# A mixture-of-experts dispatch that goes out in four batches of tokens, with two chunks of the shared expert behind the expert loop

## The edit

Each expert gets a region of fixed place in the DRAM table (4096 + 128 rows), so a row's slot needs only the number of earlier rows of the same expert. Routing goes in four batches of 8 tiles: after each batch, matmuls of the one-hot rows give the ranks, a running count carries over to the next, and the 16 scatters of that batch can start. A table computed later (`rowtab`) tells the expert loop where each of its tiles lies; 79 tiles are run in place of 80. The 80 fills of the slot table become 16 spare tiles, and 16 more, one behind each expert's last row.

The gate is taken apart by linearity: the product with x is made before the mask is there, the product with the context rides as 16 more columns of the gather, and the centred weights take the mean out; the norm's factor is applied to the logits. Every row of x2 is staged once in its own buffer (before: twice, in a ring of six). An id is kept in the row with the first slot, and the loop finds whether a row is the first or second copy by comparing. Shared chunks 0 to 5 are made before the expert loop, 6 and 7 behind it (`EARLY` 6, before 8); their second product uses other PSUM banks.

```diff
-SLOT_TILES = 80
-SLOTS = SLOT_TILES * P
-ROW = D + 1
+SLOT_TILES = (2 * TOK + E * (P - 1)) // P
+SPARE_TILES = 16
+RG = TOK + P
+ROW = D + 2
 WD = D + 2
+XW = D + E
 DUMP = 2 * TOK
 BIG = 1e30
 EPS = 1e-5
 ROUND = 1.5 * 2.0 ** 23
-STAGES = 6
+GT = 8
+EARLY = 6
...
-            for n in range(SLOT_TILES):
-                sp.dma_start(slot_rows[n * P:(n + 1) * P, :], fill[:, :]).then_inc(filled, 16)
+            for n in range(SPARE_TILES):
+                sp.dma_start(slot_rows[E * RG + n * P:E * RG + (n + 1) * P, :], fill[:, :]).then_inc(spare_filled, 16)
...
+            sp.wait_ge(fill_rows_ready, 1)
+            for e in range(E):
+                sp.reg_load(sp_row[e % 4], fill_row[0:1, e:e + 1])
+                at = sp.snap(sp_row[e % 4], min_val=e * RG, max_val=e * RG + TOK)
+                sp.dma_start(slot_rows[bass.ds(at, P), :], fill[:, :]).then_inc(filled, 16)
+
+            sp.wait_ge(h_ready, 2 * 4)
+            sp.dma_start(b2[:, :, 0:D], be2.partition_broadcast(P)).then_inc(biases_loaded, 16)
+
+            def load_slots(i, u):
+                sp.reg_load(sp_row[u], rowtab[0:1, bass.ds(4 * i + u, 1)])
+                at = sp.snap(sp_row[u], min_val=0, max_val=E * RG + (SPARE_TILES - 1) * P)
+                sp.dma_start(xs[:, u, :], slot_rows[bass.ds(at, P), :]).then_inc(xs_loaded[u], 16)
+
+            def load_later(i, u):
+                sp.wait_ge(x_turned, 4 * i + u - 3)
+                sp.wait_ge(id_copied, 4 * i + u - 3)
+                load_slots(i, u)
+
             sp.wait_ge(etab_ready, 1)
-            sp.dma_start(b2[:, :, 0:D], be2.partition_broadcast(P)).then_inc(biases_loaded, 16)
-
-            def load_slots(i, u):
-
-                sp.dma_start(xs[:, u, :], slot_rows[bass.ds((4 * i + u) * P, P), :]).then_inc(xs_loaded[u], 16)
-
-            for u in range(STAGES):
-                sp.wait_ge(scattered[u], 2 * 16 * len(range(u, TILES, STAGES)))
+            sp.wait_ge(spare_filled, 16 * SPARE_TILES)
+            sp.wait_ge(filled, 16 * E)
+            sp.wait_ge(scattered, 16 * 2 * TILES)
             for u in range(4):
                 load_slots(0, u)
             with sp.Fori(1, SLOT_TILES // 4) as i:
                 for u in range(4):
-
-                    sp.wait_ge(x_turned, 4 * i + u - 3)
-                    sp.wait_ge(id_copied, 4 * i + u - 3)
-                    load_slots(i, u)
+                    load_later(i, u)
+            for u in range(SLOT_TILES % 4):
...
-            pool.wait_ge(filled, 16 * SLOT_TILES)
...
-                if T % HT == 0:
-                    pool.wait_ge(routed, T // HT + 1)
+                pool.wait_ge(routed, T // GT + 1)
                 pool.wait_ge(staged, T + 1)
                 for w in range(2):
                     pool.indirect_dma_start(
                         out=slot_rows, out_offset=bass.IndirectOffsetOnAxis(ap=slot[:, w, T:T + 1], axis=0),
-                        in_=stage[:, T % STAGES, w, :], in_offset=None).then_inc(scattered[T % STAGES], 16)
+                        in_=stage[:, T, :], in_offset=None).then_inc(scattered, 16)
+
...
+            act.wait_ge(ctx_gated, 1)
+            act.wait_ge(split_step, 5)
+            act.activation(ctx_sb[:, :, 0:E], psQ, ACT.Copy, scale=-0.5).then_inc(ctx_gate_read, 1)
+            for n in range(8):
+                act.wait_ge(nat_turned, n + 1)
+                if n >= 2:
+                    act.wait_ge(x_gated, n - 1)
+                for c in range(KC):
+                    ins = act.activation(xT[:, n % 2, c, :, :], psT[n % 2][c][:, :, :], ACT.Copy)
+                ins.then_inc(nat_copied, 1)
+            act.wait_ge(x_gated, 8)
+            act.activation(xk[:, :, D:XW], psL, ACT.Copy).then_inc(x_gate_ready, 1)
...
+                act.activation(stage[:, T, 0:D], xk[:, T, 0:D], ACT.Identity, scale=sm[:, 1, T:T + 1],
+                               bias=sm[:, 4, T:T + 1]).then_inc(staged, 1)
+
+            def exponentials(g):
+                act.wait_ge(shifted, g + 1)
+                act.activation(orig[:, GT * g:GT * g + GT, :], t1[:, :, :], ACT.Exp).then_inc(expd, 1)
+
...
+            for g in range(TILES // GT):
+                s = slice(GT * g, GT * g + GT)
+                act.wait_ge(var2_ready, g + 1)
+                act.activation(sm[:, 3, s], sm[:, 2, s], ACT.Ln).then_inc(log2_ready, 1)
+                act.wait_ge(log2_ready, g + 1)
+                act.activation(sm[:, 1, s], sm[:, 3, s], ACT.Exp, scale=-0.5).then_inc(std2_ready, 1)
+                exponentials(g)
+                for pair in range(GT // 2):
+                    stage_tile(GT * g + 2 * pair)
+                    if pair:
+                        turned2(GT // 2 * g + pair - 1)
+                    stage_tile(GT * g + 2 * pair + 1)
+                turned2(GT // 2 * g + GT // 2 - 1)
+                if g:
+                    for m in range(MS):
+                        shared_silu_half(g - 1, m)
+                    if g < TILES // GT - 1:
+                        act.preload_act_table_set("natural_log_exp_and_others")
+            for g in range(TILES // GT - 1, EARLY):
                 for m in range(MS):
-                    shared_silu_half(g, m)
-            for g in range(2, EARLY):
-                for m in range(MS):
-                    for T in staged_by(2 * g + m):
-                        stage_tile(T)
...
+            def ranks(g):
+                pe.wait_ge(oh_ready, g + 1)
+                out_ = psR[:, GT * g:GT * g + GT, :]
+                pe.matmul(out_, before[:, :], ohb[:, GT * g:GT * g + GT, :], start=True, stop=False)
+                pe.matmul(out_, onesb[:, :], base_e[:, :].unsqueeze(1).to_broadcast([P, GT, E]), start=False, stop=False)
+                if g:
+                    pe.matmul(out_, onesb[:, :], prevb[:, g, :].unsqueeze(1).to_broadcast([P, GT, E]),
+                              start=False, stop=False)
+                for t in range(GT - 1):
+                    later = GT - 1 - t
+                    mm = pe.matmul(psR[:, GT * g + t + 1:GT * g + GT, :], onesb[:, :],
+                                   ohb[:, GT * g + t, :].unsqueeze(1).to_broadcast([P, later, E]),
+                                   start=False, stop=(t == GT - 2))
+                mm.then_inc(ranked, 1)
+
+            def shared_h(g, m):
+                if g:
+                    if m == 0:
+                        pe.wait_ge(act_ready, 2 * g - 1)
+                    else:
+                        pe.wait_ge(z_used, 2 * g)
+                else:
+                    pe.wait_ge(maskT_ready, B)
+                    pe.wait_ge(maskT_act, B)
+                for w, ps_ in ((sw1, psT[m][0]), (sw3, psT[m][1])):
+                    for c in range(KC):
+                        mm = pe.matmul(ps_[:, :, :].rearrange("p a b -> p (a b)"), w[:, c, m * P:(m + 1) * P],
...
+            for T in range(GT):
+                gather(T)
+            for T in range(GT, GT + 4):
+                gather(T)
+            turn2(0)
+            turn2(1)
+            gather(GT + 4)
+            gather(GT + 5)
+            turn2(2)
+            turn2(3)
+            gather(GT + 6)
+            ranks(0)
+            gather(GT + 7)
+            for g in range(1, TILES // GT):
+                n = GT * (g + 1)
+                more = n < TILES
+                if more:
+                    gather(n)
+                    gather(n + 1)
+                pe.wait_ge(x2T_ready, 2 * g)
+                shared_h(g - 1, 0)
+                if more:
+                    gather(n + 2)
+                    gather(n + 3)
+                turn2(4 * g)
+                turn2(4 * g + 1)
+                if g >= 2:
+                    shared_z(g - 2)
+                if more:
+                    gather(n + 4)
+                    gather(n + 5)
+                turn2(4 * g + 2)
+                turn2(4 * g + 3)
+                ranks(g)
+                if more:
+                    gather(n + 6)
+                    gather(n + 7)
+                shared_h(g - 1, 1)
+            pe.wait_ge(totals_ready, 1)
+            pe.wait_ge(x2_ready, TILES)
+            pe.matmul(psN, onesb[:, :], prevb[:, TILES // GT, :], start=True, stop=True).then_inc(counted, 1)
+            pe.wait_ge(x2T_ready, TILES // 2)
+            for g in range(TILES // GT - 1, EARLY):
+                shared_h(g, 0)
                 shared_z(g - 1)
+                shared_h(g, 1)
             shared_z(EARLY - 1)
...
+            def x2_stats(T):
+                dve.wait_ge(x2_ready, T + 1)
+                return dve.bn_stats(stats[:, T, :], xk[:, T, 0:D])
+
+            def take(*Ts):
+                for T in Ts:
+                    if T >= TILES:
+                        continue
+                    dve.wait_ge(gathered, T + 1)
+                    dve.tensor_tensor(xk[:, T, :], psC[T % 2][:, 0:XW], xk[:, T, :], ALU.add).then_inc(x2_ready, 1)
+                    if T % GT:
+                        x2_stats(T - 1)
...
+            def select(g):
```

(137 more changed lines are left out.)

516 lines of the change are left out of this document (218 added, 298 removed).

## The program it belongs to

```python
x = x + xattn_ref(ctx_1024, layernorm(x))       # DTW alignment of 77 context rows to 1024 rows; not touched
x = x + ffn_ref(layernorm(x), gate_w, gate_b, We1, be1, We2, be2, We3, be3, ws1, bs1, ws2, bs2, ws3, bs3)

def _gate(xf, gate_w, gate_b):                   # E = 16 experts in G = 4 groups, TOPK_G = 2, TOPK = 2
    scores = softmax(xf @ gate_w.T)
    orig = scores
    scores = scores + gate_b
    sg = scores.reshape(T, G, E // G)
    group_scores = jax.lax.top_k(sg, 2)[0].sum(-1)
    _, gidx = jax.lax.top_k(group_scores, TOPK_G)
    keep = jax.nn.one_hot(gidx, G).sum(axis=1) > 0
    scores = jnp.where(keep[:, :, None], sg, -jnp.inf).reshape(T, E)
    _, idx = jax.lax.top_k(scores, TOPK)
    return jnp.take_along_axis(orig, idx, axis=1), idx

combine = (one_hot(idx, E) * weights[..., None]).sum(1)
h1 = einsum('td,edi->tei', xf, We1) + be1        # T = 4096 tokens, D = 256, I = 128
h3 = einsum('td,edi->tei', xf, We3) + be3
yo = einsum('tei,eid->ted', silu(h1) * h3, We2) + be2
y = einsum('te,ted->td', combine, yo)
z = silu(xf @ ws1 + bs1) * (xf @ ws3 + bs3) @ ws2 + bs2   # two shared experts, 256 wide
return y + z
```

## The kernel as it stood

| what | value |
|---|---|
| time before, median of 3 runs | 533.05 us (532.87 to 533.08) |
| the profiled execution: its own time / its span | 534.39 us / 532.6 us |
| mean granted TensorE clock of that execution | 0.792 |
| busy: PE, DVE, ACT, POOL | 308.2, 369.0, 180.5, 163.5 us |
| POOL scatters of rows (L473): count, busy, mean, idle before them | 64, 64.3 us, 1005 ns, 55.6 us |
| granted clock and PE busy, 240 to 255 us | 0.83, 8.05 of 15 us |
| granted clock and PE busy, 255 to 270 us | 0.83, 13.96 of 15 us |
| granted clock and PE busy, 300 to 315 us | 1.00, 15.00 of 15 us |
| PE, DVE busy, 400 to 430 us (expert loop) | 29.98, 19.33 of 30 us |
| PE, DVE busy, 512 to 533 us (tail) | 0.00, 17.10 of 21 us |
| expert loop: first rows landed / last product ends | 356.4 / 494.0 us |

### One profiled run, no edit

The page is one execution under the profiler, slowest core; times in us unless marked ns, Lnnn a source line. Parts: engine busy times, 40 slices in busy tenths (PEclk is TensorE's granted clock), DMA queues, the critical chain, the costliest instruction groups (busy, mean ns, idle before and its releaser), DMA issues.

```text
span 532.6 us, 10075 instructions
## 1 busy us (share of the span) xinstructions
PE 308.2 (58%) x2103; PEld 222.7 (42%) x2105; DVE 369.0 (69%) x2025; ACT 180.5 (34%) x455; POOL 163.5 (31%) x186
## 2 busy tenths in 40 slices
PE   5770000000000787985878999639999999999000
PEld 4660000000000454532334655428988888888000
DVE  4839999999999268578694344325666666666397
ACT  3454000000000014657124755305666666666000
POOL 8000000000000002210067777733655555555200
PEclk9885555555555767998799999878999999999655
DMA  8302898999990300000027222233554444442599
GB/s 331 149 3 71 254 304 197 185 184 199 201 310 10 92 0 2 0 1 0 1 70 258 105 103 100 99 109 103 158 156 151 152 150 122 156 143 89 203 388 354
DMA packets 54961, 75.37 MB, mean 142 GB/s; under 512 B 11206, under 2 KB 45324, under 8 KB 53263
## 3 DMA queue, kind: packets, MB, share of 16 engines
q1 hardware_dynamic: 47983, 58.15, 39.5%
q0 software_dynamic: 6912, 16.83, 8.9%
q10 hardware_dynamic: 32, 0.02, 0.0%
HBM read 39.42 MB, written 37.64 MB: 145 GB/s over the span
## 4 chain that ended last, share of the span: by engine, by line
DVE 40%; PE 34%; POOL 9%; DMA 8%; issue 5%; ACT 3%; SPq 0%; DVEq 0%; POOLq 0%; ACTq 0%
PE psT L850 14%; POOL slot_rows L473 9%; PE psT L860 7%; DVE xk L1278 5%; PE psD L840 3%; DVE V L1042 3%; DMA slot_rows<-stage,slot 3%; DVE R L1010 3%; DVE A L1048 3%; DVE M L1016 3%; DVE F L1008 2%; DVE mask L1038 2%; PE psT L748 2%; PE psC L738 2%; DVE M L1006 2%
## 5 line engine op out<-in xcount | busy, mean ns | idle before, releaser
L481 POOL DMA_INDIRECT results<-ys,idx x80 | 78.8, 986 | 65.5 <-issue 36.5
L850 PE MATMUL psT<-xsT,w_now 128*128 128x128 f32 x640 | 89.6, 284 | 0.7 <-ACT xsT L632 0.3
L679 PE MATMUL psT<-onesb 128*128 128x512 bf16 x24 | 8.6, 529 | 136.0 <-DVE mask L1038 136.0
L850 PEld LDWEIGHTS psT<-xsT,w_now 128*128 128x128 f32 x640 | 79.2, 195 | 6.1 <-issue 2.7
L473 POOL DMA_INDIRECT slot_rows<-stage,slot x64 | 64.3, 1005 | 55.6 <-DVE slot L1200 36.4
L464 POOL TENSOR_SCALAR x2n<-xk,sm 128x256 f32<-128x256 f32 x16 | 9.0, 566 | 210.3 <-DVE sm L1074 199.5
L797 PE MATMUL psT<-x2T,sw 128*128 128x512 f32 x128 | 59.9, 620 | 11.7 <-DVE silu L1092 11.7
L679 PEld LDWEIGHTS psT<-onesb 128*128 128x128 bf16 x24 | 3.0, 130 | 141.1 <-issue 140.4
L1266 DVE SCALAR_TENSOR_TENSOR hgT<-psT,w,sg 128x128 f32<-128x128 f32 x80 | 28.0, 351 | 34.3 <-ACT sg L639 31.2
L860 PE MATMUL psT<-w,hgT 128*128 x160 | 49.4, 391 | 0.7 <-DVE hgT L1266 0.7
L630 ACT ACTIVATE w_now<-w 128x256 f32 x80 | 33.3, 417 | 45.7 <-PE psD L840 44.1
(11 more groups left out here) (179 smaller groups left out, 629.0 us busy)
## 6 DMA issues: line engine op xcount, KB each, us to landing
slot_rows<-fill SPq DMA_DIRECT2D x80, 128.5 KB, 8.1
xs<-slot_rows SPq DMA_DIRECT2D x80, 128.5 KB
xk<-in_x SPq DMA_DIRECT2D x8, 1024.0 KB, 11.2
back<-results SPq DMA_DIRECT2D x8, 1024.0 KB, 8.3
out<-xk SPq DMA_DIRECT2D x8, 512.0 KB, 8.5
w<-in_L_ffn_We SPq DMA_DIRECT2D x1, 2048.0 KB, 12.5
b<-in_L_ffn_be SPq DMA_DIRECT2D x1, 2048.0 KB, 13.0
cost_skew<-zeros SPq DMA_DIRECT2D x6, 264.0 KB, 2.8
```

What stands on the lines that cost most here:

```text
L481: pool.indirect_dma_start(out=results, out_offset=bass.IndirectOffsetOnAxis(ap=idx[:, u:u + 1], axis=0), in_=ys[:, u, :], in_offset=None, ...
L850: mm = pe.matmul(psH[c % 2][:, lo:lo + P], w_now[:, c % 2, k, lo:lo + I], xsT[:, c % 2, k, :], start=(k == 0), stop=(k == KC - 1))
```

## A guess before measuring

It took the scatters to bound the stretch before the loop, with TensorE nearly as full. From 533 us it took 25 for the earlier loop and 2 for one tile, added 10 for the tail: 516 us, 8 in 10 between 501 and 529.

## On the chip

Slower: a run takes 0.71% more time than it did.

The changed kernel takes 536.28 us (median of 39 runs, 533.21 to 539.86) against 532.86 us for the kernel before (39 runs, 528.11 to 535.17). The ratio is 1.0071, with a 95% interval of 1.0053 to 1.0088: it is slower, by 3.4 us in the medians. The profiled execution took 535.29 us, with a span of 533.5 us and a mean granted clock of 0.778.

The account below looks back on a forecast made before the run.

Parts of the forecast that it names:

- The scatters end near 305 and are no longer what the loop waits for: Before the expert loop: first scatter near 217 us, scatters done near 305; TensorE's remaining shared chunks then hold the loop.
- The tail gives back about 10 us: Behind the loop: chunks 6 and 7 add about 9 us of VectorE work and some TensorE waits, counted +10 us.
- The loop starts near 331, which saves 25 us: Expert loop's start: near 331 us in place of 356, with chunks 3, 4, 5 and part of 2 left at 282.
- the last batch routed at 282: Streamed routing before the loop: 20 to 25 us of VectorE work a batch, so the last is routed near 282 us.
- the rival: Streamed stretch: TensorE falls to half clock, loop starts near 355, kernel takes about 542 us; slower had chance 0.07.
- The wait for VectorE before each second half: Shared chunks before the loop: TensorE waits for VectorE's addition before each second half, about 13 us a chunk.
- chunks 0, 1 and part of 2 as done under the routing: Streamed batches: only chunks 3, 4, 5 and part of 2 would be left for TensorE at 282 us.
- One tile less saves 1.7 us: Expert loop: running one tile fewer saves 1.7 us, (494.0 - 356.4) / 80.

## Looking back

### Why the prediction was wrong

**The main cause.** The time before the expert loop was filled by two things side by side: 64 row scatters (to 353 us) and eight chunks of the shared expert on TensorE (to 347.8 us). The change took the scatters off the path, which now end at 310, and left the loop waiting for TensorE, whose chunks had also become slower. To gain there at all, two chunks had to go behind the loop, where they are hidden only in part. The loop's start gains 12.4 us (356.6 to 344.2), the tail loses 12.1 (38.0 to 50.1), and the loop itself 1.2. The two parts run apart show it. The streamed dispatch with all eight chunks ahead of the loop took 548.75 us, with the loop starting at 369.7, later than in the kernel before. The old dispatch with two chunks last took 545.85 us, with the start moved by only 2.6 us. Both together take 536.28 us, and the kernel before 532.86. In the streamed kernel all eight chunks are done near 368 us, 20 us later than before. Two causes were measured, each by itself and with six chunks ahead: the lower clock that TensorE is granted between its waits (11.6 us of the loop's start) and the second product's use of the first one's PSUM banks (5.4 us). Without the first the kernel took 523.73 us, without the second 529.00. No run took both away at once, so how they add up is not shown.

**The scatters end near 305 and are no longer what the loop waits for: right.** The first went at 217.9 (forecast 217) and the last scatter ended near 310. But the last batch was routed at 289 (forecast 282), and these 7 us count in the next step.

**The tail gives back about 10 us: right, a little low.** It was 12.1 us. The path goes through TensorE's 19.3 us of shared work between the last product and the second group of results, with VectorE's eight groups of 3.27 us mostly behind it.

**The loop starts near 331, which saves 25 us: the step that failed.** It started at 344.2, and saved 12.4. The forecast was added up from the last batch routed at 282, by VectorE's work alone, and about 3.75 chunks behind it at about 13 us each, (331 - 282) / 13. The last batch was routed at 289.0, 7 us late, and from there to the loop it took 55.2 us in place of 49. Neither term had the lower clock in it; that stood only in the rival. TensorE was granted 0.50 from 188 to 217.5 us and 0.67, 0.83 and 0.81 in the three stretches to 289, where it waits again and again: 15.4 us in all for staged rows, 9.8 for the choice of experts, 8.9 for two kinds of additions on VectorE. Halves of a chunk took 5.2, 6.1 and 6.2 us, against 3.7 at full clock. With small extra matmuls in those waits, and otherwise only 2.5 us of added waits, the granted clock was 0.92 to 1.00, the last batch was routed at 281.5, the loop started at 332.6, and the kernel took 523.73 us. So 11.6 of the 13.2 us by which the forecast start was missed are the clock. At full clock the 13 us a chunk is about right: one took 13.0 us (306.68 to 319.67).

The Trainium skill, in "TensorE: Matmul & The Clock Gate", section "Loop structure matters more than you think", says that the loop nest decides whether the matmuls stay warm (at the higher clock), and draws a long DMA wait between every matmul as the bad case. This trace agrees on the loop nest, with 0.50 granted in a stretch in which TensorE was busy for 16.0 of 29.5 us; the waits here were other ones, for ScalarE and VectorE, and none was over 5 us.

**The rival was named and held too cheap.** The prediction had TensorE at half clock as its way to end slower, with a start near 355 and 542 us, and gave 7% to the slower side. It assumed half clock for every chunk. The clock was at half for part of the stretch only, and the time came out between.

**The wait for VectorE before each second half: seen, and its share is measured.** The forecast put a chunk at about 13 us because the second products had moved into the PSUM banks of the first, which VectorE must read out before the next half may write. With the second products in two banks that the gather had left, a chunk takes 10.3 us, the loop starts at 338.8 and the kernel takes 529.00 us.

**What was not asked: whether work woven into the batches is free.** The forecast counted chunks 0, 1 and part of 2 as done under the routing, for nothing but VectorE's share of them. With all shared work taken out of the batches the last batch was routed at 272.7 instead of 289, and the loop started at 338.8; with the same free banks for the second product and the work left in the batches it started at 338.8 too. In the batches each half of a chunk stands ahead of gathers that VectorE waits for (11.5 us of such waits, 5.4 without it), and VectorE has 5.7 us of shared work of its own there, so the chunks are paid for in routing.

**One tile less saves 1.7 us: did not show.** The loop of 79 tiles took 139.2 us against 138.0 for 80. TensorE's work in it fell from 135.9 to 134.6 us, but its idle time there grew from 2.0 to 4.7 us. In the other kernels with 79 tiles the loop took 137.0 to 140.9 us (138.3 with all chunks ahead of it). Why its length moves so stays open; so do some 2 us of the difference in the medians (3.4 against 0.9 between the two profiled executions), which single runs, spread over 7 us, can't place.

**How many chunks belong last.** With four chunks behind the loop the kernel took 533.82 us: the loop starts 20.7 us earlier than with two, and the tail is 17.8 us longer. From all eight ahead to six, a chunk cost about 13 us ahead of the loop ((369.7 - 344.2) / 2) and 6 behind it ((50.1 - 38.3) / 2). From six to four it gave 10.4 and cost 8.9, and at four the loop already waits 8.0 us for its first rows.

### What to carry to other kernels

When two engines finish a stage almost together, taking one off the path gains only the distance to the other; look for the second before counting the first's time, and try each part of a compound change alone. A stage cut into batches turns steady matmuls into bursts between waits, so price them at the clock that such bursts get, and try cheap matmuls in the waits before giving up on the batches. "Perfetto Trace Analysis" in the Trainium skill, section "Optimization Strategy", says that interleaving stretches whose most contended engine differs may help. Here it brought the scatters 42 us forward, which alone gained no time (548.75 us against 532.86), and shared chunks put between the gathers in TensorE's order gained nothing either (the loop started at 338.8 us with and without).

### What the runs showed of the hardware

Adding 276 matmuls of 128 by 256 in bfloat16, 34.9 us of TensorE's busy time, made the changed kernel 12.5 us faster in the medians (536.28 to 523.73). From 188 to 217.5 us TensorE was busy for 16.04 of 29.5 us in the changed kernel and was granted 0.50; with the extra matmuls in its waits it was granted 0.92. The clock fell behind short waits. In the changed kernel TensorE was granted 1.00 from 181 us on, while it made the transposes of the mask (181.03 to 185.48) and then waited 1.05 us, ran six matmuls in 0.85 us and waited 1.28 us. In the second of these waits the clock fell (the windows there, columns as in the windows above):

```profile
187.40:187.80 0.40, 0.00 (x0) 0.00 (x0) 0.40 (x2) 0.40 (x3) 0.00 (x0) 0.96 0.27 79
187.80:188.20 0.40, 0.00 (x0) 0.00 (x0) 0.40 (x3) 0.14 (x1) 0.00 (x0) 0.50 0.16 49
```

A scatter of 128 rows kept its median of 960 ns, 1.26 us from issue to issue, also where it ran beside VectorE's routing.
